# Decoder block on one core: the first half's pair sums move from TensorE's identity products to VectorE's tensor_reduce

## What was changed

In the first half (groups 0 and 1) the blocks of `fpv` are added by VectorE: `sum_values` reduces over the pairs of one position into `fn`, which `square_values` and `gate_values` then read in place of PSUM. Position 0 of that half has one pair only, so its weighted values are written straight into `fn`. The second half keeps the identity products. Apart from that, position 0 of both halves no longer has a filter step on VectorE: ScalarE's silu reads the transposed rows in PSUM and applies the filter's weight as its scale, in one instruction for each of two column blocks. The lists of calls of all engines and BANKS are new throughout; of these the diff keeps VectorE's, TensorE's and ScalarE's last stretch. In VectorE's list `head_rstd(0)`, the inverse root of the first half, now stands behind all `weigh_values`. In TensorE's list the second half's sums stand ahead of the first `transpose_f`. In ScalarE's list `ready_roots`, the square root of one column, stands last.

```diff
+VECTOR_SUMS = (0, 1)
...
+        def summed(g):
+            by = g in VECTOR_SUMS
+            return f"f_summed{int(by)}", 1 + sum((i in VECTOR_SUMS) == by for i in range(g))
+
+        def values_of(g):
+            c, l0, l1 = GROUPS[g]
+            return fn[:, c, l0 * D:l1 * D] if g in VECTOR_SUMS else place("sums", g)[:, 0:(l1 - l0) * D]
+
+        def convolved(j):
+            return sum(2 * (i % L > 0) for i in range(j))
...
             def silu_conv(j):
-                eng.wait_ge(S_("conv"), 2 * (j + 1))
                 if j >= 3:
                     eng.wait_ge(S_("fvk_made"), j - 2)
                     eng.wait_ge(S_("fproj_made"), j - 2)
+                if j % L == 0:
+                    eng.wait_ge(S_("h2T_made"), j + 1)
+                    for k in range(KT):
+                        last = eng.activation(uT[:, j % 3, k, :], place("h2T", j)[:, k * P:(k + 1) * P], ACT.Silu,
+                                              scale=cw[:, k, 1:2])
+                    last.then_inc(S_("uT"), 1)
+                    return
+                eng.wait_ge(S_("conv"), convolved(j + 1))
                 eng.activation(uT[:, j % 3, :, :], conv[:, j % 2, :, :], ACT.Silu).then_inc(S_("uT"), 1)
...
-                eng.wait_ge(S_("f_summed"), g + 1)
+                eng.wait_ge(S_(summed(g)[0]), summed(g)[1])
                 if l0 == 0 and c:
                     eng.wait_ge(S_("f_var"), next(g for g in range(len(GROUPS)) if GROUPS[g][0]))
-                eng.activation(fsq[:, l0 * D:l1 * D], place("sums", g)[:, 0:(l1 - l0) * D], ACT.Square)\
+                eng.activation(fsq[:, l0 * D:l1 * D], values_of(g), ACT.Square)\
...
-                    src = place("h2T", j)[:, k * P:(k + 1) * P]
-                    if l == 0:
-                        eng.tensor_scalar(conv[:, j % 2, k, :], src, cw[:, k, 1:2], None, ALU.mult)\
-                           .then_inc(S_("conv"), 1)
-                    else:
-                        eng.wait_ge(S_("prev"), prev_of(j - 1) + k + 1)
-                        eng.scalar_tensor_tensor(out=conv[:, j % 2, k, :], in0=src,
-                                                 scalar=cw[:, k, 1:2], in1=prev[:, (j - 1) % 2, k, :],
-                                                 op0=ALU.mult, op1=ALU.add).then_inc(S_("conv"), 1)
+                    eng.wait_ge(S_("prev"), prev_of(j - 1) + k + 1)
+                    eng.scalar_tensor_tensor(out=conv[:, j % 2, k, :], in0=place("h2T", j)[:, k * P:(k + 1) * P],
+                                             scalar=cw[:, k, 1:2], in1=prev[:, (j - 1) % 2, k, :],
+                                             op0=ALU.mult, op1=ALU.add).then_inc(S_("conv"), 1)
...
+                if l == 0 and group_of(j) in VECTOR_SUMS:
+                    if j == 0:
+                        eng.wait_ge(S_("gated"), TILES)
+                    eng.tensor_tensor(heads(fn[:, c, 0:D]), heads(fvk[:, j, 0:D]),
+                                      amat[:, c, 0:H].unsqueeze(2).to_broadcast([P, H, HD]), ALU.mult)\
+                       .then_inc(S_("f_pv"), 1)
+                    return
...
+            def sum_values(g):
+                c, l0, l1 = GROUPS[g]
+                eng.wait_ge(S_("f_pv"), L * c + l1)
+                eng.wait_ge(S_("f_pv_pool"), 3 * c + l1 - 1)
+                for l in range(max(l0, 1), l1):
+                    last = eng.tensor_reduce(fn[:, c, l * D:(l + 1) * D], fpv[:, c, pair(l) * D:pair(l + 1) * D]
+                                             .rearrange("p (m n) -> p n m", n=D), AX.X, ALU.add)
+                last.then_inc(S_(summed(g)[0]), 1)
...
-                                  place("sums", g)[:, 0:(l1 - l0) * D].rearrange("p (l n) -> p l n", l=l1 - l0),
+                                  values_of(g).rearrange("p (l n) -> p l n", l=l1 - l0),
                                   fqg[:, L * c + l0:L * c + l1, P:P + D], ALU.mult)\
...
-            conv_step(4)
             pair_weights(0)
-            turn_queries_cos(3)
+            turn_queries_add(2)
+            turn_queries_add(3)
             weigh_pairs(0)
             weigh_pairs(1)
-            turn_queries_add(2)
+            pair_dots(2)
             weigh_values(0)
-            turn_queries_add(3)
+            weigh_pairs(2)
+            pair_dots(3)
+            conv_step(5)
+            weigh_pairs(3)
             weigh_values(1)
-            pair_dots(2)
-            conv_step(5)
-            pair_dots(3)
-            weigh_pairs(2)
-            weigh_pairs(3)
+            weigh_values(2)
+            weigh_values(3)
             conv_step(6)
-            weigh_values(2)
+            sum_values(0)
+            pair_dots(4)
             conv_step(7)
+            sum_values(1)
+            turn_queries_cos(5)
+            turn_queries_cos(6)
+            turn_queries_add(5)
+            pair_weights(1)
+            pair_weights(2)
             gate_values(0)
-            weigh_values(3)
-            head_var(0)
-            turn_queries_cos(5)
-            pair_dots(4)
-            pair_weights(1)
+            pair_dots(5)
+            turn_queries_add(6)
+            turn_queries_cos(7)
             weigh_pairs(4)
-            turn_queries_cos(6)
-            weigh_values(4)
-            turn_queries_add(5)
-            turn_queries_add(6)
-            head_var(1)
-            head_rstd(0)
-            pair_dots(5)
-            gate_values(1)
-            pair_weights(2)
-            turn_queries_cos(7)
             weigh_pairs(5)
             pair_dots(6)
-            weigh_values(5)
             turn_queries_add(7)
             weigh_pairs(6)
             pair_dots(7)
+            weigh_values(4)
             weigh_pairs(7)
+            weigh_values(5)
+            head_var(0)
+            head_var(1)
             weigh_values(6)
+            weigh_values(7)
+            head_rstd(0)
+            gate_values(1)
             head_var(2)
+            head_var(3)
             gate_values(2)
-            weigh_values(7)
             head_rstd(1)
-            stats3(0)
-            stats3(1)
-            head_var(3)
             head_var(4)
             gate_values(3)
             head_rstd(2)
             gate_values(4)
+            stats3(0)
+            stats3(1)
             stats3(2)
             stats3(3)
             stats3(4)
...
             transpose_h2(0)
+            project_b(0)
+            transpose_h2(1)
             project_a(0)
-            transpose_h2(1)
             transpose_h2(2)
-            project_b(0)
-            project_b(1)
+            project_a(1)
             transpose_h2(3)
-            project_a(1)
             project_a(2)
             project_a(3)
+            project_b(1)
+            project_b(2)
             transpose_h2(4)
-            project_b(2)
             project_b(3)
+            transpose_h2(5)
+            project_a(4)
             project_b(4)
-            project_a(4)
-            transpose_h2(5)
             transpose_h2(6)
-            sum_pairs(0)
+            project_a(5)
             transpose_h2(7)
-            project_a(5)
             project_a(6)
-            sum_pairs(1)
             project_a(7)
             project_b(5)
             project_b(6)
             project_b(7)
+            sum_pairs(2)
+            sum_pairs(3)
+            sum_pairs(4)
             transpose_f(0)
             transpose_f(1)
             project_out(0)
-            sum_pairs(2)
+            transpose_f(2)
             project_out(1)
-            sum_pairs(3)
-            sum_pairs(4)
-            transpose_f(2)
+            transpose_f(3)
             project_out(2)
-            transpose_f(3)
             transpose_f(4)
             project_out(3)
             project_out(4)
...
             square_values(0)
-            keep_prev(6)
-            silu_conv(6)
             silu_conv(7)
-            copy_gates(4)
-            copy_gates(5)
             copy_gates(6)
-            square_values(1)
             copy_gates(7)
-            ready_roots()
             copy_values(5)
             copy_values(6)
             copy_values(7)
+            square_values(1)
+            square_values(2)
+            square_values(3)
+            square_values(4)
+            root_values(1)
             copy_fT(0)
             copy_fT(1)
-            square_values(2)
-            root_values(1)
-            square_values(3)
+            root_values(2)
+            copy_fT(2)
             spread_of(2, 0)
             spread_of(2, 1)
-            square_values(4)
-            copy_fT(2)
-            root_values(2)
+            copy_fT(3)
             spread_of(2, 2)
+            spread_of(2, 3)
             finish(0)
-            spread_of(2, 3)
-            finish(1)
-            copy_fT(3)
+            copy_fT(4)
             spread_of(2, 4)
             spread_of(2, 5)
-            copy_fT(4)
+            finish(1)
             finish(2)
+            spread_of(2, 6)
             finish(3)
-            spread_of(2, 6)
             finish(4)
```

(195 more changed lines are left out.)

165 lines of the change are left out of this document (83 added, 82 removed).

## The computation

```python
x_prev = pad(x, one position in front)[:, :l]
x = silu(x_prev * conv_w[:, 0] + x * conv_w[:, 1])     # position 0 has no x_prev
q, k, v, g = silu(x @ Wq), x @ Wk, x @ Wv, x @ Wg      # 16 heads; k is 8 wide, v 16 wide
q, k = rotary(q), rotary(k)
qk[l, m] = (q[l] . k[m]) * weight[l, m] / sqrt(8)      # m <= l only
o[l] = sum over m <= l of qk[l, m] * v[m]
o = (o - mean(o)) / sqrt(var(o) + 1e-5)                # per head
out = (silu(g) * o) @ Wout
x = layernorm(x + out)
```

## The kernel as it stood

| what | before |
|---|---|
| median of 3 runs | 156.12 us |
| the profiled execution, its own time | 156.21 us |
| its span | 154.4 us |
| TensorE busy | 138.6 us (90%) |
| VectorE busy | 106.1 us (69%) |
| ScalarE busy | 83.4 us (54%) |
| GpSimd busy | 90.4 us (59%) |
| TensorE's granted clock, mean | 0.998 |
| chain that ended last, by engine | TensorE 70%, GpSimd 9%, VectorE 9%, issue 6%, ScalarE 3% |
| first transpose of the third layer (TensorE) starts | 99.17 us |
| four transposes on end (two tiles' worth, L1549) | 0.63 us |

### One profiled run, no edit

One profiled execution on the slowest core, in us unless ns is written; L12 is line 12 of the kernel. 1 busy time (PEld: TensorE's weight loads), 2 busy tenths in 40 slices (PEclk: granted clock), 3 DMA queues, 4 the chain that ended last, 5 costly groups with the idle time before them and its releaser, 6 DMA issues.

```text
span 154.4 us, 3511 instructions
## 1 busy us (share of the span) xinstructions
PE 138.6 (90%) x1164; PEld 106.4 (69%) x1164; DVE 106.1 (69%) x295; ACT 83.4 (54%) x220; POOL 90.4 (59%) x165
## 2 busy tenths in 40 slices
PE   7999999989999999689999999789995999698750
PEld 5645666676878878469998999566673678585520
DVE  0088989999998988874721144424899989999621
ACT  3032485226575955437533454789597727424891
POOL 6664399992505487337840054757688716664682
PEclk9999999999999999999999999999999999999999
DMA  5999299500000012290767856313100000000123
GB/s 129 421 366 378 84 292 314 162 11 4 0 6 2 0 38 72 83 297 29 248 234 203 273 170 162 114 68 104 34 0 0 0 2 0 4 0 0 61 78 135
DMA packets 11345, 17.67 MB, mean 114 GB/s; under 512 B 1216, under 2 KB 7872, under 8 KB 11200
## 3 DMA queue, kind: packets, MB, share of 16 engines
q1 hardware_dynamic: 10128, 14.97, 29.0%
q0 software_dynamic: 768, 2.10, 4.5%
q10 hardware_dynamic: 432, 0.39, 0.8%
HBM read 11.69 MB, written 5.77 MB: 113 GB/s over the span
## 4 chain that ended last, share of the span: by engine, by line
PE 70%; POOL 9%; DVE 9%; issue 6%; ACT 3%; POOLq 0%; DVEq 0%; ACTq 0%
PE psum L1554 18%; PE psum L1710 8%; PE psum L1571 8%; PE psum L1723 8%; PE psum L1549 6%; PE psum L1621 6%; PE psum L1637 5%; PE psum L1563 2%; PE psum L1760 2%; PE psum L1695 2%; POOL rstd L634 2%; PE psum L1651 2%; POOL rstd L521 1%; POOL slot_w L622 1%; PE psum L1642 1%
## 5 line engine op out<-in xcount | busy, mean ns | idle before, releaser
L1554 PE MATMUL psum<-wts,uT 128*128 128x400 f32 (+2 forms) x72 | 20.6, 423 | 1.5 <-ACT ys L857 1.2
L1178 DVE TENSOR_TENSOR early<-psum,con 128x1024 f32<-128x1024 f32 x16 | 18.8, 1216 | 1.2 <-PE psum L1621 1.1
L504 POOL TENSOR_TENSOR early<-early 128x256 f32<-128x256 f32 x16 | 12.9, 828 | 6.7 <-issue 2.8
L1554 PEld LDWEIGHTS psum<-wts,uT 128*128 128x128 f32 x72 | 12.4, 190 | 6.0 <-ACT ys L857 1.4
L561 POOL DMA_INDIRECT og<-ys_d,pos x8 | 8.0, 998 | 12.5 <-DMA ys_d<-ys 10.2
L796 ACT ACTIVATE h<-x,total 128x256 f32<-128x256 f32 x24 | 12.0, 501 | 4.5 <-DVE x L1210 4.5
L512 POOL TENSOR_TENSOR on<-og,ors 128x256 f32<-128x256 f32 x8 | 5.3, 681 | 15.2 <-DVE ors L1149 15.2
L1248 DVE TENSOR_TENSOR aT<-zsil,psum 128x512 f32<-128x512 f32 (+1 forms) x8 | 4.9, 620 | 12.6 <-ACT zsil L848 8.9
L1571 PE MATMUL psum<-wts,early 128*128 128x512 f32 x28 | 13.2, 600 | 0.0
L751 ACT ACTIVATE early<-psum 128x512 f32<-128x512 f32 x8 | 4.8, 598 | 11.8 <-PE psum L1571 7.3
L521 POOL TENSOR_TENSOR rstd<-rstd,con 128x1 f32<-128x1 f32 x16 | 10.0, 624 | 1.3
(11 more groups left out here) (164 smaller groups left out, 359.2 us busy)
## 6 DMA issues: line engine op xcount, KB each, us to landing
xs_d<-zeros SPq DMA_DIRECT2D x2, 896.0 KB, 8.3
slot_w<-experts SPq DMA_DIRECT2D x7, 256.0 KB, 3.7
xs<-xs_d SPq DMA_DIRECT2D x6, 256.0 KB, 3.2
ys_d<-ys SPq DMA_DIRECT2D x6, 256.0 KB, 2.6
wts<-weights SPq DMA_DIRECT2D x1, 1426.0 KB, 8.8
x_sb<-x_rows SPq DMA_DIRECT2D x2, 512.0 KB, 9.2
x_sb<-experts SPq DMA_DIRECT2D x4, 256.0 KB, 4.7
out<-x SPq DMA_DIRECT2D x8, 128.0 KB, 1.7
```

The source lines that it names most:

```text
L504: eng.tensor_tensor(dst[:, :, s, :], src[:, :, 1 - s, :], tab[:, :, s, :], ALU.mult)\
L1178: eng.tensor_tensor(probs[:, i % 2, 2 * half:2 * half + 2, :, :, :].rearrange("p g f m n -> p (g f m) n"), place("scores", i)[:, 2 * half: ...
L1554: last = eng.matmul(dst, lhsT[:, k, :], w[:, k, :], start=(k == 0), stop=(k == KT - 1))
```

## Measured

Change in run time: +4.8%.

The changed kernel takes 163.57 us (median of 4 runs, 162.81 to 164.96) against 156.09 us: a ratio of 1.0485, 95% interval 1.0437 to 1.0534. It is 7.5 us slower.

A forecast was written before the change was run, and what follows sets the result against it. In the third layer TensorE was to bound up to 128 us, VectorE's order of work from 130 us. A tail 2.4 us later less 1.4 us gained made 1.0 us more: 157.1 us, 8 in 10 between 154.0 and 159.6 us.

The forecast's parts named there:

- the postponed root: Third layer, VectorE: inverse root of the first half, 3.0 us, moved behind the last weighing, to end near 139.8 us.
- gained by the chain: Third layer: 1.4 us counted against the 2.4 us later tail, for a shorter entry and fewer TensorE products.
- the shorter entry: Start of the third layer: a shorter way in, part of the 1.4 us counted as gained, not sized alone.
- TensorE's shorter list: Third layer, ahead of the last values: fewer TensorE products, part of the 1.4 us counted as gained.
- the credit that didn't come: Third layer: the 1.4 us gain counted for the shorter entry and TensorE's shorter list ahead of the last values.
- The way to the other side: Third layer: 4.6 us off TensorE bring second-half values 3 us forward, projections overlap VectorE: 154.0 us; faster by over 0.3%: 0.33.

## Looking back

### Why the prediction was wrong

The prediction was 157.1 us, between 154.0 and 159.6; 163.6 us were measured. The direction was right, the size was not.

The main cause of the outcome is the move of the sums to VectorE. In the lists of the kernel before, position 0 by silu's scale alone gives 155.7 us, and with the first half's sums moved as well it is 161.2 us: 5.5 us. VectorE's own time (0.69, 1.02 and 1.93 us of reductions in a stretch where it was busy 8.88 of 10 us) is on the path in full, because the root of the first half stands behind it on the same engine: with the sums moved that root began 4.0 us later (130.45 against 126.47 us). TensorE then had nothing to do, for 4.57 us in that order and for 5.84 us in the whole change, and its granted clock was 0.50 when work returned. In the old order, with the reductions cut to a sixteenth of their columns and TensorE's old products kept as mere load, the kernel took 156.6 us, with the whole reductions and the same load 161.8 us. The second cause is the new order of the first two layers: with the old order there and all else as changed, 160.8 us against 163.6 us. The 5.5 us were measured in the old order of the lists; no run put the products back in the new one. 5.5 and 2.8 us less the 0.5 us that silu's scale gains are 7.8 us, against 7.5 us for the whole.

Step by step:

- Up to 128 us TensorE was taken as the bound, with VectorE close behind. That holds for 120 to 130 us alone. In the 10 us before and after, VectorE was the busier of the two already in the kernel before (columns: TensorE, its weight loads, VectorE, ScalarE, GpSimd, then the clock):

```profile
110.00:120.00 10.00, 8.09 (x44) 6.27 (x44) 9.51 (x30) 7.29 (x23) 8.32 (x19) 1.00 0.00 0
...
130.00:140.00 10.00, 8.62 (x46) 7.29 (x45) 9.58 (x26) 3.09 (x7) 5.71 (x7) 1.00 0.01 2
```

  With the reductions added VectorE is the bound (9.83 of 10 us in 120 to 130 us), and what TensorE sheds is worth little: with whole reductions in the old order, 161.2 us without its 20 products and 161.8 us with them, within both runs' spread.
- The reductions were put at 2.9 us. They took 3.63 us; the one of four terms 1.93 us instead of 1.3.
- VectorE's last weighing was to end near 136.8 us and the postponed root near 139.8 us. Measured 139.38 and 142.06 us, which is 136.6 and 139.3 us once the 2.8 us by which the third layer starts late are taken off. These times were right, in part by luck: the reductions took 0.7 us more than the forecast added, and 0.9 us came back at a place that it did not name and no run shows.
- The first two layers were taken as unchanged, though every list in them was new. They ended 2.8 us later. This is the largest single miss.
- 1.4 us were counted as gained by the chain, for the shorter entry and TensorE's shorter list. At the last output product nothing of it is left. This was a guess, and no row carried it. The entry alone, measured in the old order, is worth 0.5 us; taking the products off TensorE cost 1.8 us where VectorE's time was kept small (158.4 us without them, 156.6 us with them as load).
- TensorE was to begin the transposes at 141.1 us. With the late start that would be 143.9 us; it was 144.37 us, since the 20 sum products ahead of them ran at the lower clock level and took 7.44 us instead of 4.5.
- Transposes and output products were put at 10.1 us. They took 11.04 us, from 144.37 to 155.41 us. The load of the square root's table, 1.28 us, stood in between: with the load back in its old place they took 9.62 us, and the wait ahead of the first output product was 0.23 us instead of 1.57.
- From the last product to the span's end 5.6 us were taken over from the kernel before. It was 6.5 us. That belongs to the new order of the third layer: the kernels with its old order have 5.6 us there, and the one with the old order in the first two layers alone has 6.5 us.

From the forecast of 157.1 us the misses add up: 2.8 (front), 1.4 (the credit that didn't come), 0.5 (start of the transposes), 0.9 (table load in the outputs) and 0.9 us (tail) are 6.5 us, and 157.1 + 6.5 = 163.6 us.

The way to the other side was half true: with 4.6 us less on TensorE the last projection ended 29.3 us after the third layer's first transpose (101.94 to 131.25 us), against 31.9 us before (99.17 to 131.10), so the second half's values did come 2.6 us earlier. They came to a VectorE that wasn't ready for them, and TensorE spent the gain, and more, in a wait of 5.84 us.

What stays open: how much of the 2.8 us in the first two layers is the order of GpSimd's stores against its scaling and how much the half clock behind that wait; the trace shows both, and no run parted them. In the traces of two variants with the same first two layers the third starts at 102.57 and 102.65 us instead of 101.94, so the 2.8 us can be up to 3.5. Nor is it shown why four terms cost 0.9 us more than three, or what the half clock ahead of the output products costs in the total: 12 products more (24 in the trace) in TensorE's wait kept the clock at 1.00, and the 20 sum products took 1.53 and 3.26 us instead of 7.44, but the median stayed at 163.6 us, with executions from 161.5 to 166.3 us.

### What to carry to other kernels

When work moves from a full engine to one that is nearly full, price it on the receiver, and read how full both are in every stretch that the work touches: its time counts in full from the moment it is the bound, and the sender's relief counts only if the sender was what others waited for. Work taken off TensorE can cost twice, since the gap it leaves, or the gap that the receiver's delay opens, may be followed by some microseconds at half clock; read the granted clock behind every gap of a kernel that depends on it. When a diff also reorders the engines' lists, compare stage by stage and don't take any stage as unchanged; and a first use of a new ScalarE table belongs where ScalarE waits anyhow.

### What the runs showed of the hardware

- A reduction of four terms that lie 256 elements apart (256 outputs) took 1.93 us, one of three 1.02 us and one of two 0.69 us, in the whole change and in five variants of it to within 0.02 us. Even with 16 outputs the four terms took 254 ns against 200 and 181 ns.
- More work can be faster: 20 products whose results nobody reads took the kernel with short reductions from 158.4 to 156.6 us.
- The same wait of TensorE, 2.14 us at 114 to 117 us, was followed by a granted clock of 1.00 in an execution of the whole change and of 0.50 in executions of two kernels that differ from it only behind that point (0.50 and 0.51 in 118 to 120 us). VectorE's root of the first half began 2.3 and 2.4 us later there, of which 0.7 and 0.6 us were already there at the third layer's start. A trace shows one execution; those of the variant with the 12 extra products went from 161.5 to 166.3 us.
